# First attention of a fused image-and-text model: stacked query parts, keys copied by DMA, another order in each head's step

## The edit

Queries: the low half of a head's query goes to the other 64 partitions of the same tile as its high half, so that one operand of 128 partitions holds both. Keys: the pair's high and low parts are put into `k_of_pair`, and GpSimd's queue copies each head's 64 rows twice by DMA into `k_t`, to both halves of the partitions; a score tile is then two matmuls instead of three. Value projection and output go by four heads instead of two. In a step the values, now of head `hd - 2`, come behind the scores, then projection and output, and the turns stand last, right ahead of the next step's scores. ScalarE copies head `hd - 1` at the start of its step; the third of the three divisions moves from ScalarE to VectorE. The writing of zeros to `xs` moves from SyncE's queue to ScalarE's; the zeroing of `q_t` falls away.

```diff
     def pe_scores(self, pe, b, hd, claim, q, k):
         for j in range(NJ):
...
-            mm = product(pe, bank[0:TR, 0:n], q(hd, j), k(hd, n), True, mask is None)
+            for part in range(2):
+                mm = pe.matmul(self.scores(hd, j), q(hd, j), k(hd, part), start=part == 0, stop=part == 1)
             mm.then_inc(self.scored.sem, 1)
...
         def step(hd):
-            self.pe_scores(pe, b, hd + 1, claim, q, k, mask)
+            self.pe_scores(pe, b, hd + 1, claim, q, k)
+            if not isinstance(b, int):
+                self.pe_values(pe, b, hd - 2, v)
             if hd in (extra or {}):
                 extra[hd](pe, b)
-            self.pe_turn(pe, b, hd, ident)
-            if not (isinstance(b, int) and hd == self.nh):
-                self.pe_values(pe, b, hd - 1, v)
             if hd in (late or {}):
                 late[hd](pe, b)
+            self.pe_turn(pe, b, hd, ident)
...
     def act_steps(self, act, b, extra=None):
         def step(hd):
+            if not (isinstance(b, int) and hd == self.nh):
+                self.act_copy(act, b, hd - 1)
+            self.act_scale(act, b, hd)
             self.act_exps(act, b, hd + 1)
             if hd in (extra or {}):
                 extra[hd](act, b)
-            self.act_copies(act, b, hd)
...
+    def act_scale(self, act, b, hd):
+        wait(act, self.inv_done, b, hd + 1)
+        for j in range(2):
...
+    def dve_scale(self, dve, b, hd):
+        wait(dve, self.inv_done, b, hd + 1)
+        p = self.prob[:, hd % 2, 2]
+        dve.tensor_scalar(p, p, self.inv_sum[:, hd % 2, 2:3], None, ALU.mult).then_inc(self.scaled2.sem, 1)
...
     def dve_steps(self, dve, b, out, extra=None, late=None):
         def step(hd):
             self.dve_max(dve, b, hd + 1)
+            if not (isinstance(b, int) and hd == self.nh):
+                self.dve_copy(dve, b, hd - 1)
+            if not isinstance(b, int):
+                self.dve_out(dve, b, hd - 2, out)
             self.dve_inverse(dve, b, hd + 1)
-            if not self.split:
-                self.dve_scale(dve, b, hd + 1)
+            self.dve_scale(dve, b, hd + 1)
             if hd in (extra or {}):
                 extra[hd](dve, b)
-            self.dve_copy(dve, b, hd)
-            if not (isinstance(b, int) and hd == self.nh):
-                self.dve_out(dve, b, hd - 1, out)
...
-    qk_at = {hd: hd // 2 + 1 for hd in steps if hd % 2 == 0}
-    v_at = {hd: hd // 2 + 1 for hd in steps if hd % 2}
-    X_AT = NH - 3
-    out_at = {hd: hd // 2 - 1 for hd in steps if hd % 2}
+    qk_at = {hd: (hd + 4) // 2 for hd in steps if hd % 2 == 0}
+    v_at = {hd: (hd + 1) // 4 for hd in steps if hd % 4 == 3}
+    X_AT = NH - 5
+    out_at = {hd: (hd - 5) // 4 for hd in steps if hd % 4 == 1}
...
+            def stack_keys(m):
+                def stack(pool, b):
+                    wait(pool, k_low, b, m + 1)
...
+                    for i in range(2):
+                        for half in range(2):
+                            pool.dma_start(k_t[HD * half:HD * half + HD, m % 2, i], k_of_pair[HD * i:HD * i + HD, m % 2])\
+                                .then_inc(k_stacked[m % 2].sem, 16)
...
-                        ins = biased_low(q_t[r, m % 2, i, 1], ring.bank(at_use("q", m))[r, 0:S], bq[r, m % KE:m % KE + 1], q_t[r, m % 2, i, 0])
+                        other = slice(HD * (1 - i), HD * (1 - i) + HD)
+                        ins = biased_low(q_t[other, m % 2, i], ring.bank(at_use("q", m))[r, 0:S], bq[r, m % KE:m % KE + 1], q_t[r, m % 2, i])
```

More of the change, by code:

```diff
@@ L383, in __init__ @@
         self.inv_sum = sb(name + "_inv_sum", [TR, 2, NJ], F32)
-        self.p_t_all = pb(f"{name}_p_t", [TR, NJ, BANK], F32)
-        self.p_t = [self.p_t_all[:, kt] for kt in range(NJ)]
+        self.p_t = pb(f"{name}_p_t", [TR, NJ, BANK], F32)
         self.p_o = pb(name + "_p_o", [128, BANK], F32)
@@ L391, in __init__ @@
         self.inv_done = Tally(sem(name + "_inv_done"), n)
-        self.scaled = Tally(sem(name + "_scaled"), NJ * n)
+        self.inv_seen = sem(name + "_inv_seen")
+        self.scaled = Tally(sem(name + "_scaled"), 2 * n)
+        self.scaled2 = Tally(sem(name + "_scaled2"), n)
         self.turned = Tally(sem(name + "_turned"), n)
-        self.na = 1 if split else 2
-        self.copied = Tally(sem(name + "_copied"), self.na * n)
+        self.copied = Tally(sem(name + "_copied"), n)
         self.copied2 = Tally(sem(name + "_copied2"), n)
         self.weighted = Tally(sem(name + "_weighted"), n)
-        self.heads_out = Tally(sem(name + "_heads_out"), n // pack)
-    def keys(self, j):
-        return TR * (j + 1) if self.causal else S
+        self.heads_out = Tally(sem(name + "_heads_out"), n // 2)
     def steps(self, b, step):
@@ L408, in steps, with scores, pe_scores @@
             step(hd)
-    def pe_scores(self, pe, b, hd, claim, q, k, mask=None):
+    def scores(self, hd, j):
+        return self.ring[(self.use(hd) + j) % len(self.ring)][0:TR, 0:S]
+    def pe_scores(self, pe, b, hd, claim, q, k):
         for j in range(NJ):
[L414 to L417, removed]
-            mm = product(pe, bank[0:TR, 0:n], q(hd, j), k(hd, n), True, mask is None)
-            if mask is not None:
-                mm = pe.matmul(bank[0:TR, TR * j:n], mask[0], mask[1], start=False, stop=True)
+            claim(pe, b, self.use(hd) + j)
+            for part in range(2):
+                mm = pe.matmul(self.scores(hd, j), q(hd, j), k(hd, part), start=part == 0, stop=part == 1)
@@ L421, in pe_scores @@
             mm.then_inc(self.scored.sem, 1)
     def pe_turn(self, pe, b, hd, ident):
-        wait(pe, self.copied, b, self.na * hd)
+        wait(pe, self.copied, b, hd)
         wait(pe, self.copied2, b, hd)
         for j in range(NJ):
[L427 to L430, removed]
+            if j < 2:
+                wait(pe, self.scaled, b, 2 * hd + j + 1)
+            else:
+                wait(pe, self.scaled2, b, hd + 1)
+            for kt in range(NJ):
+                mm = pe.transpose(self.p_t[:, kt, TR * j:TR * j + TR], self.prob[:, hd % 2, j, TR * kt:TR * kt + TR], ident[0:TR, 0:TR])
@@ L431, in pe_turn @@
         mm.then_inc(self.turned.sem, 1)
     def pe_values(self, pe, b, hd, v):
-        if hd % self.pack == 0:
-            wait(pe, self.heads_out, b, hd // self.pack)
-        at = self.gw * (hd % self.pack)
+        if hd % 2 == 0 and hd > 0:
+            wait(pe, self.heads_out, b, hd // 2)
+        wait(pe, self.copied2, b, hd + 1)
         for kt in range(NJ):
[L438 to L449, removed]
+            p = tuple(self.prob_t[:, hd % 2, part, kt] for part in range(2))
+            mm = matmul3(pe, self.p_o[:, 0:S], v(hd, kt), p, kt == 0 and hd % 2 == 0, kt == NJ - 1 and hd % 2 == 1)
@@ L470, in act_exps, with act_copy, act_steps @@
             wait(act, self.max_done, b, NJ * hd + j + 1)
[L471 to L498, removed]
+            act.activation(self.prob[:, hd % 2, j], self.scores(hd, j), ACT.Exp, bias=self.neg_max[:, hd % 2, j:j + 1],
+                           accum_out=self.row_sum[:, hd % 2, j:j + 1]).then_inc(self.exp_done.sem, 1)
+    def act_copy(self, act, b, hd):
+        wait(act, self.turned, b, hd + 1)
+        if hd > 1:
+            wait(act, self.weighted, b, hd - 1)
+        split_high(act, self.prob_t[:, hd % 2, 0], self.p_t[:, :, 0:S]).then_inc(self.copied.sem, 1)
+    def act_steps(self, act, b, extra=None):
         def step(hd):
-            if self.split:
-                self.act_scale(act, b, hd)
+            if not (isinstance(b, int) and hd == self.nh):
+                self.act_copy(act, b, hd - 1)
+            self.act_scale(act, b, hd)
             self.act_exps(act, b, hd + 1)
@@ L515, in dve_max @@
             wait(dve, self.scored, b, NJ * hd + j + 1)
-            u = self.use(hd) + j
-            dve.tensor_reduce(self.neg_max[:, hd % 2, j:j + 1], self.ring[u % len(self.ring)][0:TR, 0:self.keys(j)],
-                              AX.X, ALU.max, negate=True).then_inc(self.max_done.sem, 1)
+            dve.tensor_reduce(self.neg_max[:, hd % 2, j:j + 1], self.scores(hd, j), AX.X, ALU.max, negate=True).then_inc(self.max_done.sem, 1)
     def dve_inverse(self, dve, b, hd):
         wait(dve, self.exp_done, b, NJ * hd + NJ)
-        if self.split:
-            wait(dve, self.scaled, b, NJ * (hd - 1))
+        wait(dve, self.scaled, b, 2 * (hd - 1))
+        wait(dve, self.scaled2, b, hd - 1)
         dve.reciprocal(self.inv_sum[:, hd % 2], self.row_sum[:, hd % 2]).then_inc(self.inv_done.sem, 1)
[L526 to L530, removed]
-    def dve_copy(self, dve, b, hd):
[L533 to L539, removed]
+    def dve_copy(self, dve, b, hd):
+        wait(dve, self.copied, b, hd + 1)
+        split_low(dve, self.prob_t[:, hd % 2, 1], self.p_t[:, :, 0:S], self.prob_t[:, hd % 2, 0]).then_inc(self.copied2.sem, 1)
     def dve_out(self, dve, b, hd, out):
-        if hd % self.pack == self.pack - 1:
```

(183 more changed lines are left out.)

27 lines of the change are left out of this document (11 added, 16 removed).

## What the kernel has to compute

```python
def _L0_attn_ref(x, Wq, bq, Wk, bk, Wv, bv, Wo, bo):      # x is a layer norm of h; the result is added to h
    q = _split_heads(x @ Wq + bq, 16)
    k = _split_heads(x @ Wk + bk, 16)
    v = _split_heads(x @ Wv + bv, 16)
    pattern = jnp.einsum('bhid,bhjd->bhij', k, q) / 8.0
    prob = jax.nn.softmax(pattern, axis=-2)
    out = jnp.einsum('bhis,bhid->bhsd', prob, v)
    ...
    return concat @ Wo + bo
```

## Baseline

| | before |
|---|---|
| median of 3 runs | 4,633.02 us (4,631.9 to 4,634.72) |
| profiled execution, own time | 4,631.74 us |
| its span | 4,630.2 us |
| TensorE matmul busy, whole span | 3,767.1 us (81%) |
| VectorE busy | 2,888.2 us (62%) |
| ScalarE busy | 2,367.9 us (51%) |
| granted TensorE clock, whole span | 0.925 |
| stretch 260 to 1,640 us (first attention): TensorE, VectorE, ScalarE | 1,307.61, 981.53, 1,054.75 us of 1,380 |

### Its profile

How to read it: one execution, slowest core, us unless ns; L and a number is a source line. 1 busy time by engine, 2 the same in 40 slices (tenths; PEclk the granted TensorE clock), 3 DMA queues, 4 the chain that set the end, 5 groups by cost and what they waited for, 6 DMA issues and landing times. The chain is left out here.

```text
span 4630.2 us, 88434 instructions
## 1 busy us (share of the span) xinstructions
PE 3767.1 (81%) x28219; PEld 3357.2 (73%) x28219; DVE 2888.2 (62%) x6907; ACT 2367.9 (51%) x6290; POOL 702.9 (15%) x847
## 2 busy tenths in 40 slices
PE   0499999999999996999999980799566119999989
PEld 0388888888888885777777760798344119899989
DVE  8577767777777775666666660566444774466656
ACT  0377777777777773555555540565222003344433
POOL 0000000000000000111111117222555006000034
PEclk9999999999999997999999995899677559999999
DMA  3700000000000000000000002555110001243333
GB/s 85 215 1 0 0 0 0 0 0 0 0 0 0 0 0 13 0 0 0 0 0 0 0 0 75 164 194 159 30 29 26 0 24 54 65 121 116 116 94 93
DMA packets 124688, 194.05 MB, mean 42 GB/s; under 512 B 20067, under 2 KB 93316, under 8 KB 123602
## 3 DMA queue, kind: packets, MB, share of 16 engines
q1 hardware_dynamic: 87570, 101.15, 7.2%
q0 software_dynamic: 35168, 91.62, 6.9%
q10 hardware_dynamic: 1888, 0.54, 0.1%
HBM read 124.04 MB, written 65.80 MB: 41 GB/s over the span
## 5 line engine op out<-in xcount | busy, mean ns | idle before, releaser
L473 ACT ACTIVATE attn_prob<-ring,attn_neg_max 96x288 f32<-96x288 f32 x777 | 377.8, 491 | 358.2 <-DVE attn_neg_max L517 357.1
L663 ACT ACTIVATE lat_prob<-lring,lat_neg_max 96x96 f32<-96x96 f32 (+2 forms) x795 | 276.0, 413 | 377.8 <-DVE lat_neg_max L696 377.8
L482 ACT ACTIVATE attn_prob<-attn_prob,attn_inv_sum 96x288 f32<-96x288 f32 x774 | 355.8, 528 | 0.2 <-DVE attn_inv_sum L524 0.2
L696 DVE TENSOR_REDUCE lat_neg_max<-lring 96x1 f32<-96x96 f32 (+2 forms) x795 | 234.8, 346 | 170.8 <-PE lring L619 166.7
L124 PE MATMUL ring<-k_t,q_t 128*96 128x288 f32 x777 | 264.2, 340 | 85.4 <-DVE k_t L1092 66.3
L517 DVE TENSOR_REDUCE attn_neg_max<-ring 96x1 f32<-96x288 f32 x777 | 305.6, 443 | 10.0 <-PE ring L126 7.7
L636 PE MATMUL lat_p_o<-lat_prob_t,lv 96*32 96x288 f32 (+2 forms) x1578 | 305.8, 330 | 0.0
L119 DVE TENSOR_TENSOR attn_prob_t<-attn_p_t,attn_prob_t 96x864 fp32r<-96x864 f32 x258 | 270.5, 1049 | 34.6 <-ACT attn_prob_t L115 32.8
L618 PE MATMUL lring<-lk_t,lq_t 128*96 128x96 f32 (+2 forms) x1590 | 265.1, 291 | 3.2 <-ACT t_t L1329 2.5
L1896 ACT ACTIVATE ex_act<-ex_p_g 128x384 f32<-128x384 f32 (+1 forms) x256 | 123.4, 482 | 273.0 <-PE ex_p_u L126 189.5
L124 PE MATMUL attn_p_o<-attn_prob_t,v 96*128 96x288 f32 x771 | 248.8, 323 | 0.0
(11 more groups left out here) (426 smaller groups left out, 12572.0 us busy)
## 6 DMA issues: line engine op xcount, KB each, us to landing
ex_raw<-in_L_ffn_ew POOLq DMA_DIRECT2D x48, 512.0 KB, 4.3
xs<-zero_rows SPq DMA_DIRECT2D x20, 640.0 KB, 8.7
ex_x<-xs SPq DMA_DIRECT2D x32, 384.0 KB, 5.8
ys<-ex_y SPq DMA_DIRECT2D x32, 384.0 KB, 2.6
ex_x<-xs SPq DMA_DIRECT2D x32, 360.0 KB, 5.1
ys<-ex_y SPq DMA_DIRECT2D x32, 360.0 KB, 4.6
sh_x<-rows SPq DMA_DIRECT2D x32, 288.0 KB, 3.7
h<-h SPq DMA_DIRECT2D x4, 1152.0 KB, 12.7
```

The source lines that it names most:

```text
L473: act.activation(self.prob[:, hd % 2, j, 0:n], self.ring[u % len(self.ring)][0:TR, 0:n], ACT.Exp, bias=self.neg_max[:, hd % 2, j:j + 1], a ...
L482: act.activation(p, p, ACT.Copy, scale=self.inv_sum[:, hd % 2, j:j + 1]).then_inc(self.scaled.sem, 1)
L663: act.activation(self.prob[:, hd % 2, self.row[j]:self.row[j] + TR * (j + 1)], self.place(hd, j), ACT.Exp, bias=self.neg_max[:, hd % 2, j: ...
L696: dve.tensor_reduce(self.neg_max[:, hd % 2, j:j + 1], self.place(hd, j), AX.X, ALU.max, negate=True).then_inc(self.max_done.sem, 1)
```

## A guess before measuring

TensorE was taken to bound the first attention, with the three engines nearly level afterwards; 2.5 us saved less 1.6 us waited, plus slightly shorter waits, gave 85 to 95 us, so 4,540 us, range 4,440 to 4,640.

## Timing with the edit

The kernel needs nearly the same time, 0.2% more.

The changed kernel takes 4,643.49 us (median of 12 runs, 4,632.37 to 4,658.78), the kernel before 4,633.11 us in the same comparison. The ratio is 1.002 with a 95% interval of 1.0011 to 1.0029: slower by 0.2%, where 2% faster had been forecast.

The account below looks back on a forecast made before the run.

Parts of the forecast that it names:

- The saved matmuls: First attention, TensorE: fewer score and value-projection matmuls remove 2.5 us in four heads, 160 us in all, if waits stay.
- The guess of 0.12 us: Value projection: estimated from 0.083 us at 128 columns and 0.138 at 288; 3.0 us become 2.15 for four heads.
- The output's wait: First attention: output needs heads VectorE copies out in the same step, behind its maxima and a low half; 1.6 us per four heads.
- The sum: First attention: 2.5 less 1.6 us, plus shorter waits from ScalarE's relief, gives 1.3 to 1.5 us in four heads, 85 to 95 us.
- The named way to a slower kernel: First attention: output's wait and query halves' wait together grow 3 us in four heads, giving about 4,665 us; chance of slower 0.14.
- The key copies: First attention: the key copies by DMA have three steps of slack and should not show.

## Afterwards

### Why the prediction was wrong

The prediction was 4,540 us; the changed kernel took 4,643.49 us against 4,633.11 before.

**The saved matmuls were right.** The forecast was 0.41 us a head for six score matmuls instead of nine; in the traces the scores of a head without a wait take 0.85 us instead of 1.24, so 0.39. The guess of 0.12 us for a value-projection matmul of 256 columns holds as well: they start 0.117 us apart.

**The output's wait was right in place and size.** The forecast was 1.6 us once in four heads, since the output needs a pair that VectorE copies out behind its maxima and a low half. TensorE waited 91.6 us in 58 such places, 1.58 us each in the mean, the largest wait of the stage.

**The step that failed was to subtract that wait and stop there.** The sum, 2.5 us won less 1.6 us lost in four heads, treats the wait as idle time that costs its own length. It costs more: behind such waits the granted clock drops to 1.2 GHz while TensorE has work, once for at least 12 us after a wait of 1.33 us. The sum had no term for the clock. The mean clock of the stage fell from 1.00 to 0.95. When each output took heads that were ready long before, with as many matmuls and the same key copies, the wait was gone, the clock was 1.00 and the kernel took 4,451.47 us, 192 us less than the changed one. This wait with the clock that falls behind it is the main cause of the outcome: the loop lost 11.5 us in each of sixteen sequences to them (95.15 us against 83.67).

The share of each can be estimated from sequences with the same number of matmuls. In the kernel that copies the finished pair out first, a sequence took 88.19 us at a clock of 1.00 and 89.83 at 0.98; in the changed kernel, 92.5 at 0.98 and 98.6 at 0.91. Taking off the same 1.6 us, a sequence of the changed kernel without falls would have taken about 90.9 us. So the waits cost 7.2 us a sequence (90.9 less 83.67; by themselves they add to 6.3), which the sum had as 6.4, and the clock 4.3 us (95.15 less 90.9), which it had at nothing: 68 us in sixteen sequences.

**The start was not in the sum at all.** The diff also moves twenty writes of zeros from SyncE's queue to ScalarE's, and the forecast left that line unpriced. Issuing them held ScalarE for 39.34 us, just ahead of the first split of the attention's input, and the first layer-norm step inside the loop came 29.35 us late. With the writes issued by SyncE again that step came 24.3 us earlier and the kernel took 4,620.94 us, 22.5 us less; the last 5 us of the late start remain, among them a longer wait for the first key copies. The Trainium skill, "DMA: Bandwidth & Descriptors", section "Issuing engines are not separate DMA queues", says that the sequencer's time to initiate a DMA "is usually small relative to the DMA itself". Here it was not small: 20 transfers of 640 KB took their issuer about 2 us each, against a median of 8.7 us from issue to landing.

**The sum, mended.** By that estimate a sequence without falls of the clock would have taken 90.9 us against 96.83 before, 95 us less in sixteen, where 85 to 95 had been forecast. The clock took about 68 us of it and the late start 29, which leaves nothing. In the traces the changed kernel reaches the next stage 3.7 us late; by the medians it is 10.4 us slower.

**The named way to a slower kernel** was that the output's wait and a longer wait for the query halves together grow by 3 us in four heads. That did not happen: the output's wait came to 1.58 us, and the scores' wait for a low half shrank from 57.9 to 40.3 us in the same stretch. The small loss came another way, by the clock and the start.

**The key copies** had been expected not to show. In the loop no wait of TensorE names them. They show only at the start: TensorE waits 2.31 us for them once in the changed kernel, and 5.50 us where the zeros that SyncE issues run beside them.

The changed kernel's runs also spread more (26 us between the lowest and the highest, 7 before). Each run's clock over the whole span is on record: 0.910 in the shortest run and 0.905 in the longest, and 0.005 of 4,640 us is 23 us, so most of the spread goes with the clock.

What stays open: why only 21 of the 58 waits were followed by a fall, and where the 0.9 us a sequence comes from that the waits cost beyond their own length.

### What to carry to other kernels

When work is taken off a TensorE-bound loop, list the new waits between its matmuls and look in the trace at the granted clock behind each: a wait of 1.58 us every four heads cost nearly twice its own length here. Place the step that another engine waits for ahead of that engine's other work of the same moment; exchanging two VectorE actions was worth 112 us. And price every line of a diff, the start as well: here a queue of large transfers was better issued by an engine that had nothing else to do until they were through.

### What the runs showed of the hardware

The granted clock of one core dropped to half after a wait of only 1.33 us in a stage where TensorE was 90% busy (1,242.87 of 1,380 us), and not after every such wait: the output at 1,010 us had the same wait of 1.33 us and was followed by matmuls at a clock of 1.00. In that stage 21 of 58 such waits were followed by a fall. With the same 614 matmul records, a sequence at a mean clock of 0.91 took 6.1 us longer than one at 0.98.

ScalarE, issuing twenty plain DMAs of 640 KB, was held for 39.34 us; SyncE, issuing the same twenty, for 43.01 us in the kernel before and for 51.09 us beside the key copies. The quickest of ScalarE's issues took 0.42 us and the median one 1.74 us, and 13.1 MB in 39.34 us is 333 GB/s. So the issuer seems to be held at the pace of the transfers; that is read from these traces and was not tested with smaller ones.
